# Eight dense blocks instead of seven in a fused graph layer and mixture of experts

### What is the reference?

```python
x = x + gnn(layernorm(x), W_self, W_neigh, b, src, dst)     # feat @ Ws + mean_of_neighbours @ Wn + b
xn = layernorm(x) * gamma + beta
logits = xn @ Wr + br
top_vals, top_idx = top_k(logits, 2);  w = softmax(top_vals)
for e in range(8):
    y += w_full[:, e] * (gelu(xn @ W1[e] + b1[e]) @ W2[e] + b2[e])
x = x + y
```

### What does the change do?

Block 33 (the 34th finished block) becomes a dense block. Its eight runs take their places in the plan directly behind those of block 27 (the 28th). The number of tiles of all lists falls from 89 to 87: every list from block 36's on ends two tiles earlier. The claim that lets the merges up to block 24 start behind the tiles of the list of block 40 is dropped; these merges (21 to 24) then start, with those up to block 28, behind the tiles of the list of block 44.

```diff
-DENSE_BLOCKS = (0, 3, 6, 9, 18, 27, 47)
+DENSE_BLOCKS = (0, 3, 6, 9, 18, 27, 33, 47)
 DENSE_GAP = (1.25, 2.3)
-MERGE_CLAIMS = ((28, 12), (32, 16), (36, 20), (40, 24), (44, 28))
+MERGE_CLAIMS = ((28, 12), (32, 16), (36, 20), (44, 28))
```

### What did one profiled run look like?

How to read it: one execution, slowest core, us unless ns; L and a number is a source line. 1 busy time by engine, 2 the same in 40 slices (tenths; PEclk the granted TensorE clock), 3 DMA queues, 4 the chain that set the end, 5 groups by cost and what they waited for, 6 DMA issues and landing times.

```text
span 1287.2 us, 22790 instructions
## 1 busy us (share of the span) xinstructions
PE 1109.9 (86%) x6492; PEld 989.9 (77%) x6493; DVE 867.4 (67%) x2814; ACT 426.7 (33%) x803; POOL 946.7 (74%) x1023
## 2 busy tenths in 40 slices
PE   0277999999989789999998999977988885999988
PEld 0156888888978779898997989866877774989977
DVE  6775665767777576867866678854577755665547
ACT  5622232332434233443533334323333320312121
POOL 5857777777776777777776767777777777777774
PEclk9889999999999899999998999988999988999989
DMA  9879998876646567676775757556667767877666
GB/s 329 285 218 354 319 316 275 261 249 197 198 138 202 176 197 232 191 230 202 222 223 181 222 170 227 185 177 206 191 202 236 222 205 208 257 223 240 213 200 223
DMA packets 177806, 289.72 MB, mean 225 GB/s; under 512 B 28048, under 2 KB 107792, under 8 KB 177552
## 3 DMA queue, kind: packets, MB, share of 16 engines
q1 hardware_dynamic: 126608, 156.39, 37.3%
q0 software_dynamic: 45504, 124.36, 33.0%
q10 hardware_dynamic: 5568, 7.47, 1.7%
HBM read 231.43 MB, written 56.68 MB: 224 GB/s over the span
## 4 chain that ended last, share of the span: by engine, by line
PE 65%; DVE 13%; issue 7%; POOL 6%; DMA 5%; SPq 1%; ACT 1%; DVEq 1%; POOLq 0%; ACTq 0%
PE bank L967 20%; PE bank L1043 16%; PE bank L1069 9%; PE bank L1077 7%; POOL ring L691 5%; PE bank L955 3%; PE bank L996 3%; PE bank L998 3%; DVE heap L1471 1%; DVE agg L1314 1%; DMA ring<-feature_table,src_sb 1%; DMA heap<-in_x 1%; PE bank L1013 1%; PE bank L1093 1%; DVE onehot L1260 1%
## 5 line engine op out<-in xcount | busy, mean ns | idle before, releaser
L691 POOL DMA_INDIRECT ring<-feature_table,src_sb x760 | 746.3, 982 | 259.6 <-issue 216.2
L967 PE MATMUL bank<-ring,onehot 128*128 128x257 f32 x1552 | 391.2, 397 | 98.2 <-issue 41.0
L967 PEld LDWEIGHTS bank<-ring,onehot 128*128 128x128 f32 x1552 | 304.4, 199 | 151.7 <-issue 105.4
L1471 DVE TENSOR_TENSOR heap<-bank,b_sb 128x512 f32<-128x512 f32 x145 | 99.9, 689 | 182.4 <-PE bank L1043 81.1
L868 ACT ACTIVATE heap<-heap 128x512 f32<-128x512 f32 x145 | 91.3, 630 | 364.0 <-DVE heap L1471 363.9
L1069 PE MATMUL bank<-heap 128*128 x712 | 176.0, 391 | 20.7 <-DVE y_out L1480 9.5
L1043 PE MATMUL bank<-row_t,heap 128*128 128x128 f32 x1424 | 175.8, 277 | 0.6 <-DVE heap L1471 0.6
L1043 PEld LDWEIGHTS bank<-row_t,heap 128*128 128x128 f32 x1424 | 170.2, 194 | 2.1 <-issue 0.8
L1069 PEld LDWEIGHTS bank<-heap 128*128 128x128 f32 x712 | 132.5, 193 | 38.8 <-issue 22.8
L1314 DVE SCALAR_TENSOR_TENSOR agg<-bank,in_first,agg 128x257 f32 x196 | 94.1, 480 | 78.2 <-PE bank L967 35.9
L1260 DVE TENSOR_TENSOR onehot<-iota,target 128x512 f32<-128x512 f32 x196 | 134.2, 685 | 6.8 <-DVE xf L1331 4.8
(11 more groups left out here) (190 smaller groups left out, 1240.1 us busy)
## 6 DMA issues: line engine op xcount, KB each, us to landing
heap<-in_w SPq DMA_DIRECT2D x290, 256.0 KB
expert_out<-empty_row SPq DMA_DIRECT2D x68, 256.0 KB
ring<-feature_table,src_sb POOLq DMA_INDIRECT x760
row<-expert_rows SPq DMA_DIRECT2D x89, 128.5 KB, 3.7
xf<-in_x SPq DMA_DIRECT2D x49, 128.0 KB
ff<-feature_table SPq DMA_DIRECT2D x49, 128.0 KB
expert_out<-inside SPq DMA_DIRECT2D x45, 128.0 KB
expert_out<-y_out SPq DMA_DIRECT2D x44, 128.0 KB
```

The lines of the kernel that those rows point to most:

```text
L691: pool.indirect_dma_start(group_row(t, i)[:, 0:D], None, x if t < RAW else table, bass.IndirectOffsetOnAxis(src_sb[:, k:k + 1], 0)).then_i ...
L967: last = pe.matmul(bank[t % 2][:, 0:D + 1], onehot[:, q, i, :], group_row(t, i), start=(i == 0), stop=(i == GT - 1))
L1471: dve.tensor_tensor(hid[S.slot(u, 2)], hidden_b[:, :].rearrange("p (k t) -> p k t", k=HK), b1_sb[:, bass.ds(e, 1), :].rearrange("p o k -> ...
```

### How fast was the old version?

| | before |
|---|---|
| median of 3 (range), us | 1283.14 (1279.58 to 1284.38) |
| profiled execution, its own time / span, us | 1288.98 / 1287.2 |
| mean granted TensorE clock | 0.964 of full speed |
| TensorE matmul (PE) busy | 1109.9 us, 86% |
| VectorE (DVE) busy | 867.4 us, 67% |
| ScalarE (ACT) busy | 426.7 us, 33% |
| GpSimd (POOL) busy | 946.7 us, 74% |
| chain of waits, by engine | PE 65%, DVE 13%, issue 7%, POOL 6%, DMA 5% |

### What happened to the run time?

New time over old: 1.0057, so slower.

| | before | changed |
|---|---|---|
| median (range), us, 19 runs each | 1283.94 (1277.3 to 1287.17) | 1290.88 (1285.46 to 1295.03) |
| ratio to before, 95% interval | | 1.0057 (1.0042 to 1.0072) |
| profiled execution, its own time / span, us | 1288.98 / 1287.2 | 1294.19 / 1292.4 |
| TensorE busy / idle in the span, us | 1109.9 / 177.3 | 1132.7 / 159.7 |
| mean granted TensorE clock | 0.964 | 0.962 |

The change makes the kernel slower by 0.57%, 7.3 us. TensorE is busy 22.8 us longer and idle 17.6 us less.

A forecast was written before the change was run, and what follows sets the result against it. TensorE and GpSimd were taken to pace the kernel in turns; +9 us for the added runs on TensorE and -4 us for GpSimd's saved issues gave +5 us, so 1288 us, range 1276 to 1300 us.

The forecast's parts named there:

- two cases that were held equally likely: Whole kernel: within 0.5% of before, chance 0.41, or slower by over 0.5%, chance 0.41; faster by over 0.5% had 0.18.
- what the change takes away: GpSimd's line: block 33's two scatters and, in the tail, two gathers of results; four issues, 5.1 us, perhaps 4 counting.
- TensorE and GpSimd take turns: Whole kernel: the two engines alternate in pacing it, and the added work falls where they change places; no size given.
- The place of the runs: Block 33's eight runs were placed in slots 121 to 139, roughly 765 to 880 us.
- What TensorE has to do for a run: TensorE: a dense run costs 3.91 us, so the eight added runs cost 31.3 us.
- the mis-sized term: Added runs on TensorE: 31.3 us less 22 us of room (19 idle, 3 clock) leaves 9 us later.
- The clock term: TensorE, 820 to 900 us: clock of 0.89 could rise when kept busy, shrinking its busy time; counted as 3 us.
- the delay is not won back: After the runs: the 9 us delay stays, as from 900 us GpSimd issues one gather each 1.28 us.
- the two tiles fewer are saved off the path: TensorE, later lists: two tiles, 7.9 us, go where TensorE has 33 us free up to 1100 us, so no gain.
- the dropped claim changes no count: GpSimd's merges: moving four from the 40th block's claim to the 44th's changes no count of issues.
- The strongest other side: Runs fit wholly into TensorE's idle time and GpSimd's four issues come off the end: 1276 us; faster by over 0.5%, 0.18.
- four issues, 5.1 us: GpSimd: block 33's two scatters and two gathers of results no longer issued, 5.1 us, of which perhaps 4 count.

### Why was the prediction right in sum, and where a term was mis-sized?

The kernel took 1290.88 us against 1283.94 us: 0.57% slower, at a ratio of 1.0057 (1.0042 to 1.0072). The forecast was 1288 us in a range of 1276 to 1300 us: the sign and the range held, and the loss was just over the bound of 0.5%, one of two cases that were held equally likely (0.41). That the sum came within 3 us is in part luck: as the points below show, the added runs cost more than forecast, and what the change takes away was worth more too.

The main cause: the eight added runs make the slots in which they lie longer, GpSimd has to wait there, and it can't catch up later. A slot is the plan's step for one group of edges. Five of the runs begin in slots 121 to 132, in which TensorE was already 59.32 of 61 us busy; with the runs these slots take 78 us. GpSimd gathers rows into a ring of buffers for at most four groups ahead, and now waits for a free one, 14.3 us instead of 4.1 us from 740 to 850 us (14.3 to 15.3 us in the four kernels with these runs). Its line of gathers has hardly a pause from there to the last group, and the last group can't be summed before its gather has landed.

The delay adds up so. By slot 133 GpSimd is 7.0 us late, counted from slot 120: 10.2 us more waiting, less 2.6 us for the two scatters that are gone, make 7.6 us. Behind that it waits another 3.0 us more than before (4.8 us instead of 1.8 from 850 to 1234 us), and the last group's first gather is 8.8 us late. Behind the last group two gathers of results are gone, 2.6 us of issues, of which no run shows alone how much comes off the end. Measured are 7.3 us (5.4 to 9.2).

Two kernels show that it is GpSimd's delay that counts. Holding only GpSimd, in the kernel before and in the same slots, by a net 5.0 us, with no work for TensorE, made it 4.5 us slower (1.9 to 7.1). Leaving block 33 out altogether brought GpSimd's wait back to 4.6 us and the time to 0.9956 of before.

Point by point:

- That TensorE and GpSimd take turns, and that the added work falls where they change places, held: TensorE had 1.7 us of idle time in slots 121 to 132, and GpSimd hardly a pause behind them.
- The place of the runs, 765 to 880 us, was right for the changed kernel: slots 121 to 138 run from 757 to 876 us in the changed kernel. What TensorE has to do for a run was right too: 250.9 us for 64 runs, 3.92 us each.
- The forecast took 22 of the 31.3 us of the added runs as absorbed by room on TensorE up to the end of the runs, 19 us of idle time and 3 us of clock, and left +9 us. This is the mis-sized term: the runs cost 13 us (some 10 to 16), by the kernel with them against the one without (1.0057 against 0.9956). Two things in it were wrong. The idle time of 19 us was read from 820 to 900 us, but in the kernel before the last slot with a run, 138, is over at 864 us, and TensorE was idle for only 10.4 us from 819 to 864 us; even up to 880 us it was 16 us. And what counts is not how late TensorE is when the runs are over (by slot 139 it was 17.1 us late, counted from slot 120, not 9) but how long GpSimd was held up, above all in slots 121 to 132, ahead of that room. GpSimd's 10.2 us of added waiting come close to the forecast 9 us, but by another way than the sum over TensorE's room.
- The clock term was nothing. The granted clock was 0.99 instead of 0.89 from 820 to 900 us and 0.92 instead of 0.97 from 900 to 1100 us; over the span it was 0.962 and 0.964.
- That the delay is not won back held for GpSimd's line and not for TensorE's: TensorE's delay fell from 15.8 us at slot 132 to 3.2 us at slot 168, while the first gathers of the same slots were 4.8 and 4.0 us late.
- What the change takes away, two scatters and two gathers of results on GpSimd's line, was forecast at 4 us. The kernel without block 33's runs was faster than before by 5.7 us (3.1 to 8.1), or 4.3 us by the medians. That the two tiles fewer are saved off the path fits: in that kernel the last group's first gather came 2.4 us earlier, about what the two scatters cost.
- That the dropped claim changes no count, and so little of the time, held: with it put back the ratio was 1.0045 (1.0027 to 1.0064).
- The strongest other side, 1276 us if the runs fitted wholly into idle time, would have needed that idle time in slots 121 to 132. The kernel with no runs at all took 1279.98 us, so even free runs would hardly have reached it; nor do four issues, 5.1 us, taken from 1283.14 us make 1276.

One reading that lies near is not borne out: that the product work which the runs add to a full TensorE is by itself what makes the slots long. With seven of eight hidden products and three of four result products of block 33 left out, the kernel still took 1287.96 us, 5.8 us more than before. TensorE had some 14.1 us less work in slots 121 to 132, but it stood idle 5.2 us longer and ran at a clock of 0.93, the slots took 76 us instead of 78, and GpSimd's wait stayed at 14.3 us. With no run at all in them they took 60 us. So it is the run in the slot that makes it long; which of its steps over TensorE, VectorE and ScalarE holds it when the products are light stays open. Whether the same runs cost less when they stand behind slot 132 was not tried either.

How near the two engines lie was tried: with 29 us of GpSimd's issues left out (one of the two gathers of results of 23 blocks) the kernel before got 16.9 us faster and the changed one 11.2 us, and TensorE was then 100.00 of 100 us busy between 1100 and 1200 us.

GpSimd has 74% of the span busy against TensorE's 86%, and yet its line sets the end: each gather of 0.98 us is followed by about 0.3 us of "issue", so that a GpSimd with 76.23 of 100 us busy has hardly a pause. The kernel before from 1100 to 1200 us (the busy times are of TensorE, its weight loads, VectorE, ScalarE and GpSimd):

```profile
1100.00:1200.00 100.00, 97.29 (x600) 88.00 (x599) 60.24 (x135) 23.23 (x45) 76.23 (x79) 1.00 0.75 236
```

By the Trainium skill, "Perfetto Trace Analysis", section "Identifying the Most-Contended Engine", the busy share is the measure of contention for GpSimd; by that rule alone GpSimd would have some room here, and the measurement decides against it. By the section "What "DMA-bound" means" of the same page a solid row of DMA slices on the issuing engine can be the limit; here the row is solid but for the 0.3 us between two, and the kernels in which GpSimd got less or more to do agree with it (16.9 us faster, 4.5 us slower).

### What carries over to other kernels?

Where an engine runs ahead of another through a ring, follow both lines slot by slot. The delay that reaches the end is that of the engine which later has no pause, and it arises while its ring is full and it has to wait; room on the other engine behind that stretch doesn't give it back. So look first for the slots in which the engine that can't catch up would be held up, and compare the added work with the room of those very slots, not with the sum of a longer stretch. Such a sum is still only a first estimate: in this kernel a run with a sixth of its products made its slots nearly as long as a whole one.

### What did the runs show that was not expected?

- Taking some 14.1 us of matmuls (an estimate from their number) out of a stretch of 78 us on a TensorE that was 95% busy shortened it by 2 us: its idle time grew by 5.2 us and its granted clock fell from 1.00 to 0.93.
- A GpSimd with 76.23 of 100 us busy in the profile was all but without a pause (0.9 us of waits for TensorE): an indirect DMA took 0.94 to 0.98 us as a rule, and about 0.3 us went by to the next.
